# Expert banks emptied by ScalarE alone, with VectorE multiplying pairs of experts from SBUF

**Profiler page.** How to read it: one execution, slowest core, us unless ns; L and a number is a source line. 1 busy time by engine, 2 the same in 40 slices (tenths; PEclk the granted TensorE clock), 3 DMA queues, 4 the chain that set the end, 5 groups by cost and what they waited for, 6 DMA issues and landing times.

```text
span 682.9 us, 17199 instructions
## 1 busy us (share of the span) xinstructions
PE 454.9 (67%) x7704; PEld 396.0 (58%) x7704; DVE 419.7 (61%) x871; ACT 181.4 (27%) x358; POOL 107.9 (16%) x70
## 2 busy tenths in 40 slices
PE   3403015844668878967778869866888678649994
PEld 3303015533557765856767757756777557548993
DVE  3686982578977636579888236589966321554223
ACT  1622102260222233620322316411222211113231
POOL 2304740042104000402140003021130000000000
PEclk9956559875879999989589989978789979778999
DMA  5031300001000000011000000101001000000000
GB/s 136 0 115 45 84 1 4 2 8 57 3 0 1 1 5 2 1 33 38 26 1 0 4 3 1 34 1 33 1 0 33 4 2 3 1 31 1 0 1 31
DMA packets 14826, 12.79 MB, mean 19 GB/s; under 512 B 2081, under 2 KB 14753, under 8 KB 14753
## 3 DMA queue, kind: packets, MB, share of 16 engines
q1 hardware_dynamic: 13200, 11.67, 5.6%
q10 hardware_dynamic: 1552, 0.03, 0.1%
HBM read 9.60 MB, written 2.10 MB: 17 GB/s over the span
## 4 chain that ended last, share of the span: by engine, by line
PE 51%; DVE 34%; issue 8%; ACT 4%; POOL 2%; DMA 1%; DVEq 0%; ACTq 0%
PE pa L337 12%; PE py L468 10%; DVE big L240 8%; PE pg L329 6%; PE pg L331 5%; PE pg L330 5%; PE pa L329 3%; PE ph L458 3%; POOL y L692 2%; PE pa L330 2%; PE pa L331 2%; DVE h L1138 1%; DVE flipped L987 1%; DVE systems L984 1%; DVE zb L942 1%
## 5 line engine op out<-in xcount | busy, mean ns | idle before, releaser
L329 PE MATMUL pg<-gu_hi,x2T_hi 128*128 128x352 f32 x256 | 101.0, 395 | 32.2 <-DVE h L1138 22.3
L1138 DVE SCALAR_TENSOR_TENSOR h<-pg,cw,sg 128x176 f32<-128x176 f32 x128 | 49.7, 396 | 81.1 <-ACT sg L600 63.3
L468 PE MATMUL py<-wd_all,hT 128*128 128x256 f32 x352 | 94.6, 418 | 0.0
L600 ACT ACTIVATE sg<-pg 128x176 f32<-128x176 f32 x128 | 40.7, 318 | 195.4 <-PE pg L331 193.2
L330 PE MATMUL pg<-gu_lo,x2T_hi 128*128 128x352 f32 x256 | 88.6, 346 | 0.0
L331 PE MATMUL pg<-gu_hi,x2T_lo 128*128 128x352 f32 x256 | 88.3, 345 | 0.0
L468 PEld LDWEIGHTS py<-wd_all,hT 128*128 128x128 f32 x352 | 73.4, 215 | 10.1
L329 PEld LDWEIGHTS pg<-gu_hi,x2T_hi 128*128 128x128 f32 x256 | 53.5, 209 | 40.2 <-DVE h L1138 26.7
L330 PEld LDWEIGHTS pg<-gu_lo,x2T_hi 128*128 128x128 f32 x256 | 53.6, 210 | 0.7
L331 PEld LDWEIGHTS pg<-gu_hi,x2T_lo 128*128 128x128 f32 x256 | 53.2, 208 | 0.0
L692 POOL TENSOR_TENSOR y<-y,R 128x511 f32<-128x511 f32 (+2 forms) x16 | 18.8, 1183 | 189.9 <-ACT R L538 189.3
(11 more groups left out here) (180 smaller groups left out, 845.9 us busy)
## 6 DMA issues: line engine op xcount, KB each, us to landing
y<-in_L_attn_hidden_states SPq DMA_DIRECT2D x8, 512.0 KB, 3.8
out_x<-y SPq DMA_DIRECT2D x4, 512.0 KB, 3.3
h<-in_L_ffn_Wg SPq DMA_DIRECT2D x8, 176.0 KB, 2.5
h<-in_L_ffn_Wu SPq DMA_DIRECT2D x8, 176.0 KB, 2.5
wd_all<-in_L_ffn_Wd SPq DMA_DIRECT2D x1, 1408.0 KB, 7.5
big<-in_L_attn_Wk SPq DMA_DIRECT2D x1, 256.0 KB, 4.7
big<-in_L_attn_Wq SPq DMA_DIRECT2D x1, 256.0 KB, 5.1
big<-in_L_attn_Wv SPq DMA_DIRECT2D x1, 256.0 KB, 5.4
```

Source lines behind the costliest of these rows:

```text
L329: pe.matmul(dst, a_hi, b_hi, start=first, stop=False)
L468: last = pe.matmul(py[:, 0:D], hT[:, at, f - f0, :], wd_all[:, f, :], start=f == 0, stop=f == FT - 1)
L600: act.activation(sg[:, e % 2, :], pg[e % 2][:, 0:I], ACT.Silu).then_inc(s["silu2_done"], 1)
L1138: dve.scalar_tensor_tensor(h[:, e * I:(e + 1) * I], pg[e % 2][:, I:2 * I], cw[:, t, e:e + 1], sg[:, e % 2, :], ALU.mult, ALU.mult).then_in ...
```

**Timings so far.**

| What | Value |
|---|---|
| Median of 3 executions | 685.71 us (678.66 to 687.39) |
| The profiled execution | 684.64 us, span 682.9 us |
| Mean granted TensorE clock in it | 0.838 |
| PE busy | 454.9 us (67%) |
| DVE busy | 419.7 us (61%) |
| ACT busy | 181.4 us (27%) |
| POOL busy | 107.9 us (16%) |
| Chain that ended last, by engine | PE 51%, DVE 34%, issue 8%, ACT 4%, POOL 2%, DMA 1% |
| PE busy in tenths, last 6 of 40 slices | 6 4 9 9 9 4 |
| DVE busy in tenths, last 6 of 40 slices | 5 5 4 2 2 3 |

**Task.**

```python
# I = 176, E = 8, K = 2, H = 256, 512 tokens per sequence
probs = softmax(einsum('bsh,he->bse', x, Wr))
topk_w, topk_idx = top_k(probs, K)
topk_w = topk_w / sum(topk_w)
combine = einsum('bsk,bske->bse', topk_w, one_hot(topk_idx, E))
g = einsum('bsh,ehi->besi', x, Wg)
u = einsum('bsh,ehi->besi', x, Wu)
h = silu(g) * u
y = einsum('besi,eih->besh', h, Wd)
out = einsum('bse,besh->bsh', combine, y)
```

**Change tried.** ScalarE now reads both halves of each expert's bank: silu of the gate half goes to `sg`, and the up half times the combine weight goes to a new buffer `uc`. Both have eight slots in place of two. TensorE and ScalarE wait on the new semaphore `gated` for the bank, and not on `h_done`. VectorE acts in every second step only, with one multiplication of 352 elements, both operands from SBUF. The transposes of chunk 0 move from step 4 to 6 of the tile's own eight, those of chunk 1 from step 7 to step 9, those of chunk 2 stay at step 11; the down products move from steps 6, 9 and 11 to 8, 11 and 13; the residual addition moves from step 12 to 14.

```diff
-STEPS = TT * E + 5
+STEPS = TT * E + 7
+HELD = 8
...
-        sg = sb("sg", [P, 2, I])
+        sg, uc = (sb(n, [P, HELD, I]) for n in ("sg", "uc"))
...
-        TRANSPOSE_AT = {4: (0, 0), 7: (0, 1), 1: (1, 2)}
+        TRANSPOSE_AT = {6: (0, 0), 1: (1, 1), 3: (1, 2)}
         EARLY = 2
-        DOWN_AT = {6: (0, 0), 1: (1, 1), 3: (1, 2)}
+        DOWN_AT = {0: (1, 0), 3: (1, 1), 5: (1, 2)}
+        def pairs_done(m, n):
+            return TT * E // 2 * m + n // 2
...
-                pe.wait_ge(s["h_done"], TT * E * m + t * E + (f1 * P - 1) // I + 1)
+                pe.wait_ge(s["h_done"], pairs_done(m, t * E + (f1 * P - 1) // I + 2))
...
                     if n >= 2:
-                        pe.wait_ge(s["h_done"], TT * E * m + n - 1)
+                        pe.wait_ge(s["gated"], TT * E * m + n - 1)
...
-                    if n >= 2:
-                        act.wait_ge(s["h_done"], TT * E * m + n - 1)
+                    if n >= HELD:
+                        act.wait_ge(s["h_done"], pairs_done(m, n - HELD + 2))
                     act.wait_ge(s["gu_ready"], TT * E * m + n + 1)
-                    act.activation(sg[:, e % 2, :], pg[e % 2][:, 0:I], ACT.Silu).then_inc(s["silu2_done"], 1)
+                    act.activation(sg[:, n % HELD, :], pg[e % 2][:, 0:I], ACT.Silu)
+                    if n == 0:
+                        act.wait_ge(s["cw_done"], m + 1)
+                    act.activation(uc[:, n % HELD, :], pg[e % 2][:, I:2 * I], ACT.Copy, scale=cw[:, t, e:e + 1]).then_inc(s["gated"], 1)
...
-                if n == 0:
-                    dve.wait_ge(s["cw_done"], m + 1)
-                if t < TT:
+                if t < TT and e % 2:
                     if t:
                         dve.wait_ge(s["hT_ready"], NHT * (TT * m + t - 1) + min(((e + 1) * I - 1) // (4 * P) + 1, NHT))
-                    dve.wait_ge(s["silu2_done"], TT * E * m + n + 1)
-                    dve.scalar_tensor_tensor(h[:, e * I:(e + 1) * I], pg[e % 2][:, I:2 * I], cw[:, t, e:e + 1], sg[:, e % 2, :], ALU.mult, ALU.mult).then_inc(s["h_done"], 1)
-                if n % E == 4 and n > E:
+                    dve.wait_ge(s["gated"], TT * E * m + n + 1)
+                    k = (n - 1) % HELD
+                    g2, u2 = (a[:, k:k + 2, :].rearrange("p e i -> p (e i)") for a in (sg, uc))
+                    dve.tensor_tensor(h[:, (e - 1) * I:(e + 1) * I], g2, u2, ALU.mult).then_inc(s["h_done"], 1)
+                if n % E == 6 and n > E:
```

More of the change, by code:

```diff
@@ L210, in build @@
             x2T_ready x2T_hi_done x2T_lo_done lg_ready lm_done exp_done cw_done
-            gu_ready silu2_done h_done hT_ready hT_done y1_done out_ok
+            gu_ready gated h_done hT_ready hT_done y1_done out_ok
             setup roots_done quarter_done y_top_done pool_y_done pool_x_done dve_0 dve_p dve_i dve_a pool_a stats_done""".split()
```

**After the run.** Run time went up by 1.0%.

The kernel after takes 692.29 us (median of 19 executions, 685.56 to 698.1) against 686.55 us for the kernel before in the same rounds (678.66 to 690.13). The ratio is 1.0101, with a 95% interval of 1.0074 to 1.0128: one per cent slower. (The ratios in this document leave out executions in a slower state of the chip, so they need not equal the quotient of the medians.) The profiled execution took 693.06 us with a span of 691.3 us, 8.4 us over the span of before.

What follows compares the result with a forecast made beforehand. TensorE and VectorE were taken to hold each other up where expert steps lie in the next sequence's inversion. Inversion gain, VectorE's saving and late down products: 685.7 - 10 - 3 + 1 = about 674 us, range 662 to 686.

Steps and rivals of the forecast that it cites:

- the term for the moved work: End of the last sequence's experts: the later down products cost up to 1 us.
- the rival it named: ScalarE waits with a transposed chunk, trailing steps delay down products behind output stage: 2 us each, three sequences, no gain, 692 us.
- The gain in the inversion: Expert steps in the next sequence's inversion: TensorE's 7.1 us of waits nearly vanish, stretch shrinks 3 to 4 us; three sequences, about 10 us.
- VectorE's own saving: VectorE's expert products: 12.7 to 8.3 us per sequence; of 4.4 us saved perhaps 1 us lies on the chain, 3 us total.
- ScalarE's second instruction: Emptying the banks: 128 more ScalarE instructions of about 318 ns, 41 us in all; nothing lost, ScalarE being busy 27%.
- The last sequence's experts: Last sequence: TensorE runs full there, so the experts keep their time, apart from later down products at the end.

**Why the prediction was wrong.**

**The forecast was 674 us, range 662 to 686; the kernel took 692.29 us, 1.0% over the kernel before (interval 0.7 to 1.3%).** The step that failed is the term for the moved work: "the later down products cost up to 1 us at the end". The forecast looked for that cost at the end of the last sequence, and the rival it named looked for it at the end of each output stage. It lies in the middle of each of three sequences: 8.8 us behind the inversion, and 5.0 us more in the output stage, where the shifted chunks delay ScalarE.

**The main cause: the later places put more of TensorE's work behind the inversion's end, and let its clock fall there.** Experts 18 and 19 stand in TensorE's order between the transposed inverse and the products that VectorE waits for. By moving the second tile's chunks two steps later, the change put three transposes and eight down instructions there, in place of six down instructions. The wait from the inverse to VectorE's first sum grew from 31.3 to 40.1 us in three sequences. With nothing but the new places put into the kernel before, it grew to 40.6 us and that kernel was 1.5% slower (1.1 to 1.9%); with the new way of emptying the banks and the old places it was 31.3 us again; with only the second tile's last two chunks taken two steps back, it fell to 33.8 us, and the kernel took 0.9994 times the time of before (0.9959 to 1.0028).

**By an estimate most of the 8.8 us is the clock, not the moved instructions.** Work that had filled TensorE's idle time ahead of the inverse was now behind it, so TensorE idled for 2.95 to 2.96 us there with the new places alone and for 3.16, 4.92 and 4.92 us in the kernel after, where TensorE was also no longer held by VectorE and had run ahead; it had been 1.34 us each time. The stretch then ran at a granted clock of 0.87, 0.84 and 0.83 in place of 1.00. The products began 7.8 us later in the three sequences. The moved instructions themselves are an estimated 2.3 us of that (0.75 us per sequence at the full clock, from rows of the last sequence); the twelve instructions of experts 18 and 19, the same ones as before, took 3.8 us longer (2.49, 3.69 and 3.68 us in place of 2.02 to 2.04). With the work taken back, 2.5 us of the 8.8 stayed, in the two sequences whose clock was still 0.85. No run changed the clock and nothing else, so the split is an estimate.

**The second cost: ScalarE's order in the output stage, 5.0 us.** Step 30 now holds a chunk to copy, and it stood ahead of the square on which VectorE's roots wait. This is near the rival that the prediction named, ScalarE waiting in its fixed order with a chunk. With the square moved ahead of step 30, on top of the early chunks, the stretch fell from 27.9 to 23.2 us, its old length, and the kernel took 676.06 us (0.9858 times before).

**The gain in the inversion came near the forecast, in part by luck.** It was put at about 10 us in three sequences; the inversion shrank by 8.1 us. Gate products no longer waited for VectorE. But the same inversions also hold a product of VectorE, into `x_top_prod`, that became 8.1 us longer in the three sequences (told below), which the forecast did not have. Neither half of the change does this alone: the new way of emptying the banks at the old places gained 5.4 us of it, the later places alone 1.5 us.

**VectorE's own saving was mis-sized.** The prediction put a pair at 0.52 us, and with GpSimd idle it takes 0.48 to 0.54 us, 0.53 at the median. But the mean was 581 ns, since some products beside GpSimd took 1.02 to 1.82 us, and the products saved 12.5 us (49.7 - 37.2) where four sequences at 4.4 us had been forecast; no stretch shows the 3 us that this was to take off the chain by themselves. Worse, VectorE's other products paid: its total rose from 419.7 to 420.9 us. VectorE and GpSimd now meet. Before, the product of the last step ran on VectorE while GpSimd was at work, and took 0.36 us, with one source in PSUM. VectorE in the kernel before:

```profile
452.67 0.36 DVE L1138 SCALAR_TENSOR_TENSOR h<-pg,cw,sg 128x176 f32<-128x176 f32 x1
```

GpSimd in the kernel before:

```profile
451.68 1.92 POOL L317 TENSOR_TENSOR tok<-tok,rs 128x1024 f32<-128x1024 f32 x1 [24.14 <-DVE rs L865]
```

VectorE in the kernel after, with both sources in SBUF, at the same place and in the inversion:

```profile
364.58 4.63 DVE L245 TENSOR_TENSOR x_top_prod<-systems,zb 128x1024 f32<-128x1024 f32 x1
...
460.37 1.30 DVE L1146 TENSOR_TENSOR h<-sg,uc 128x352 f32<-128x352 f32 x1
```

GpSimd in the kernel after:

```profile
364.32 3.11 POOL L245 TENSOR_TENSOR big<-systems,zb 128x1024 f32<-128x1024 f32 x1 [3.13 <-DVE zb L965]
...
459.37 1.91 POOL L322 TENSOR_TENSOR tok<-tok,rs 128x1024 f32<-128x1024 f32 x1 [25.39 <-DVE rs L873]
```

The product of 352 elements takes 1.30 us and ends 0.39 us behind GpSimd's (461.67 and 461.28). The inversion's product into `x_top_prod` had taken 1.90 us in each of these sequences, because VectorE had come to it late, held by an expert step, when GpSimd's instruction had ended; now VectorE arrives just behind GpSimd's start and it takes 4.58 to 4.63 us, 1.78 us of them (369.21 - 367.43) behind GpSimd's end. The Trainium skill, page "SBUF — State Buffer", section "SBUF: two separate sides", says that a VectorE instruction with two SBUF inputs and a GpSimd instruction that reads SBUF exclude each other, and the first to start keeps the ports to its end. The trace agrees in both cases. What it costs VectorE is seen where GpSimd lost instead. With the square moved, GpSimd and VectorE in the third sequence:

```profile
493.78 5.42 POOL L248 TENSOR_TENSOR big<-systems,zb 128x1024 f32<-128x1024 f32 x1 [0.40 <-DVE zb L968]
494.06 1.94 DVE L248 TENSOR_TENSOR x_top_prod<-systems,zb 128x1024 f32<-128x1024 f32 x1
```

Here GpSimd's instruction, though recorded as the first to start, took 5.42 us and not 3.11, VectorE's took 1.94 us, and the inversion 31.8 us, against 4.63 and 34.8 us in the kernel after. So the recorded starts do not always tell who waits (the last section counts the cases). A gain of VectorE's time turned partly into a wait for GpSimd.

**ScalarE's second instruction** took 405 ns and not 318; what that alone costs was not tried. TensorE's wait for it right behind the combine weights was 2.2, 3.8 and 1.6 us, where it had waited 1.8, 2.4 and 1.7 us for `h` there. The last sequence's experts, forecast unchanged, took 56.7 us and not 55.1, in every run with the new way of emptying the banks (56.7 to 57.3) and not with the places alone (55.4). The mean clock in them was 0.96 and had been 1.00, which by itself would be about 2 us of 56.7 (an estimate); why it is lower there was not tried.

**The prediction's strongest way to the other side**, ScalarE waiting with a chunk and down products pushed behind the output stage, had the right time, 692 us, by luck and by other terms: it took the gain as nothing and the cost as 2 us per sequence in the output stage. The gain was 8.1 us and the costs were 8.8, 5.0, 3.0 and 1.6 us.

**The third cost: 3.0 us between the flipped output and the first residual sum.** VectorE is busy for 9.47 of 10.58 us of this stretch in the second sequence, and the stretch grew by 1.24 us there. The last pair's product is 0.94 us longer than the single one was (1.30 and 0.36 us), and the next product, into `R`, now also falls beside GpSimd's next instruction. VectorE in the kernel before and after:

```profile
452.95 1.72 DVE L874 TENSOR_TENSOR R<-tok,v_beta 128x1024 f32<-128x1024 f32 x1
461.59 2.93 DVE L882 TENSOR_TENSOR R<-tok,v_beta 128x1024 f32<-128x1024 f32 x1
```

These 2.15 us are offset by 0.47 us from a shorter product into `tok` and by 0.45 us less wait for the down products. With the last pair's product moved ahead of the flipping, on top of the two other moves, the stretch fell to 17.8 us in three sequences, under the 24.8 us of before, and the kernel took 670.22 us (0.9762 times before).

**Left open:** how the 8.8 us split between clock and work beyond the estimate above, why the clock was lower in the last sequence, and what ScalarE's second instruction costs by itself.

**What to carry to other kernels.**

When work is shifted by some steps in a woven order, look at each place where another engine waits for this one (here TensorE behind the inverse, ScalarE ahead of the square) and count the instructions that the shift puts in front of it; the same shift of two steps cost 2.9 us per sequence in one stage (8.8 / 3) and nothing in the recurrence. Filler belongs where its engine idles, ahead of the awaited result, not behind it; here that also kept the clock up (1.00 at the old places, 0.83 to 0.87 in the kernel after), and the clock was the larger part of the cost. And before an operand is moved from PSUM to SBUF on VectorE, see what GpSimd does at that time.

**What the runs showed of the hardware that was not expected.**

An instruction of VectorE with both sources in SBUF took 1.30 us beside GpSimd and 0.52 us without it, and one of 1,024 elements 4.63 us and 1.90 us; with one source in PSUM, the product of 176 elements kept its 0.36 us beside GpSimd. So a VectorE that becomes faster can arrive inside a GpSimd instruction that it used to miss, and lose 2.7 us to it.

Which of the two waits does not follow from their recorded starts. The traces of the kernel after and of five experiments hold 18 such meetings in the inversion, with GpSimd's instruction recorded 0.24 to 0.28 us ahead each time. In 14 of them GpSimd had been idle for 2.18 to 3.13 us before, and VectorE's product took 4.55 to 4.67 us. In the other 4 GpSimd's previous instruction had ended only 0.4 us before; there VectorE's took 1.89 to 1.97 us and GpSimd's 4.96 to 5.42 us in place of 3.02 to 3.16. Why is not shown.

Over all eight profiled executions, TensorE's clock in the 9 to 15 us behind an idle stretch (the first products' stretch) was 1.00 in each case where the idle time had been 1.17 to 1.43 us, 0.76 to 0.89 behind 2.95 to 4.92 us, and both 1.00 and 0.85 behind 2.0 to 2.1 us; so the idle time right ahead of a stretch does not settle its clock alone.
